# A decoder layer over eight batches: a sine session three slots later, and a norm's last step on another engine

**Profile.** One profiled execution on the slowest core, in us unless ns is written; L12 is line 12 of the kernel. 1 busy time (PEld: TensorE's weight loads), 2 busy tenths in 40 slices (PEclk: granted clock), 3 DMA queues, 4 the chain that ended last, 5 costly groups with the idle time before them and its releaser, 6 DMA issues.

```text
span 1422.1 us, 21411 instructions
## 1 busy us (share of the span) xinstructions
PE 1180.3 (83%) x7586; PEld 496.3 (35%) x7586; DVE 900.1 (63%) x2359; ACT 901.4 (63%) x1023; POOL 439.7 (31%) x506
## 2 busy tenths in 40 slices
PE   6684889888998888889898889988888888989764
PEld 3342333334343343424333243433434243323212
DVE  4728455767567665657566675677666576646655
ACT  5452676685766856676666857568566766666651
POOL 5235113422253222612245122532226122300120
PEclk9797899999999999999999999999999999999886
DMA  6103465565747654485636657476554756688710
GB/s 179 40 1 89 101 177 151 142 181 130 178 127 163 167 152 142 119 202 132 165 110 148 195 127 184 132 159 170 142 148 126 180 139 163 186 207 240 263 46 17
DMA packets 104897, 206.87 MB, mean 145 GB/s; under 512 B 10385, under 2 KB 66321, under 8 KB 104785
## 3 DMA queue, kind: packets, MB, share of 16 engines
q1 hardware_dynamic: 103696, 201.51, 54.6%
q0 software_dynamic: 1088, 3.93, 0.7%
HBM read 184.43 MB, written 20.97 MB: 144 GB/s over the span
## 4 chain that ended last, share of the span: by engine, by line
PE 51%; DVE 22%; ACT 9%; issue 7%; DMA 6%; POOL 3%; SPq 1%; DVEq 0%; ACTq 0%
PE psM L1582 18%; PE psO L1740 10%; PE psM L1593 7%; PE psS L1719 5%; PE psM L1653 5%; ACT ex L846 3%; PE psO L1701 3%; DMA mask_t<-mask_dram 3%; PE psS L1686 3%; ACT ex L838 2%; DMA scratch<-stag 2%; DVE mask_t L1022 2%; POOL y L733 2%; DVE stag L1126 2%; DVE stag L1122 1%
## 5 line engine op out<-in xcount | busy, mean ns | idle before, releaser
L846 ACT ACTIVATE ex<-psS 128x1024 f32<-128x1024 f32 x512 | 507.7, 1025 | 283.8 <-PE psS L1719 282.4
L1740 PE MATMUL psO<-ex,vals 128*17 128x512 f32 x2048 | 279.6, 618 | 17.4 <-issue 8.3
L707 POOL TENSOR_SCALAR_AFFINE_SELECT ex<-ex 128x256 f32<-128x256 f32 (+1 forms) x224 | 111.5, 512 | 513.8 <-ACT ex L838 513.5
L1719 PE MATMUL psS<-q_st,k_st 64*128 64x512 f16 x1024 | 196.7, 396 | 39.0 <-ACT ex L846 37.0
L1022 DVE SCALAR_TENSOR_TENSOR mask_t<-mask_t 128x512 f32<-128x512 f32 x236 | 167.7, 713 | 58.3 <-DMA mask_t<-mask_dram 58.1
L838 ACT ACTIVATE ex<-psS 128x1024 f32<-128x1024 f32 x160 | 162.6, 1023 | 5.1 <-PE psS L1686 4.9
L1719 PEld LDWEIGHTS psS<-q_st,k_st 64*128 64x128 f16 x1024 | 46.3, 93 | 294.4 <-ACT ex L846 150.3
L1593 PE MATMUL psM<-ident,stag 128*128 128x128 f16 x1024 | 79.7, 230 | 64.3 <-DVE stag L1130 29.6
L1145 DVE CAST stag<-psM 128x512 f16<-128x512 f32 x64 | 44.2, 690 | 139.6 <-PE psM L1653 139.6
L1686 PE MATMUL psS<-q_st,k_st 128*128 128x384 f16 (+3 forms) x512 | 98.9, 308 | 24.6 <-ACT ex L838 16.6
L919 ACT ACTIVATE k_st<-psM 128x1024 f16<-128x1024 f16 x64 | 66.0, 1031 | 69.8 <-PE psM L1593 69.0
(11 more groups left out here) (145 smaller groups left out, 1782.7 us busy)
## 6 DMA issues: line engine op xcount, KB each, us to landing
mask_t<-mask_dram SPq DMA_DIRECT2D x236, 512.0 KB, 4.9
scratch<-stag SPq DMA_DIRECT2D x64, 256.0 KB, 3.1
k_st<-scratch SPq DMA_DIRECT2D x128, 128.0 KB, 6.2
q_st<-scratch SPq DMA_DIRECT2D x128, 128.0 KB, 4.0
q_st<-mask_dram SPq DMA_DIRECT2D x10, 512.0 KB, 7.3
k_st<-mask_dram SPq DMA_DIRECT2D x10, 512.0 KB, 6.7
xT<-xT_dram SPq DMA_DIRECT2D x8, 512.0 KB, 7.1
ctxT<-ctxT_dram SPq DMA_DIRECT2D x8, 512.0 KB, 4.7
```

Of the source, the lines that this page charges most:

```text
L707: nc.gpsimd.affine_select(out=view, in_=view, compare_op=ALU.is_ge, fill=0.0, base=0, pattern=[[0, view.shape[1]], [1, P]], channel_multip ...
L846: nc.scalar.activation(ex2(g), pair(b, 2, g)[:, :], ACT.Exp, scale=DH ** -0.5).then_inc(sem["exps2"], 1)
L1719: i = mm(pair(b, 2, n)[:, j * BANK:(j + 1) * BANK], k_st[rows, h, kb * P:(kb + 1) * P], q_st[rows, h, :], start=True, stop=True)
L1740: ins = mm(psO[cross_side(b, q)][32 * stream:32 * stream + VW, :], vals2[:, kb, 2 * q + hh, :], ex2(2 * i + hh)[:, j * BANK:(j + 1) * BANK ...
```

**Old kernel.**

| | before |
|---|---|
| median of 3 runs | 1421.99 us (1421.43 to 1423.16) |
| profiled execution, time | 1423.33 us |
| profiled execution, span | 1422.1 us |
| TensorE (PE) busy | 1180.3 us, 83% |
| ScalarE (ACT) busy | 901.4 us, 63% |
| VectorE (DVE) busy | 900.1 us, 63% |
| GpSimd (POOL) busy | 439.7 us, 31% |
| mean granted TensorE clock | 0.953 |

**Reference program.**

```python
# x: (8, 512, 256), 16 heads of 16; layernorm without weights
def self_attn(x):                      # causal
    q_amp = softplus(x @ Wq_amp.T); k_amp = softplus(x @ Wk_amp.T)       # split in heads
    q_phi = pi * tanh(x @ Wq_phi.T); k_phi = pi * tanh(x @ Wk_phi.T)
    q_amp /= sqrt(mean(q_amp**2, -1) + 1e-6)                             # per head; k_amp alike
    scores = (q_amp*cos(q_phi)) . (k_amp*cos(k_phi)) + (q_amp*sin(q_phi)) . (k_amp*sin(k_phi))
    return softmax(causal(scores / 4 * exp(log_scale))) @ v @ Wo.T
def cross_attn(x, ctx, mask):          # differential: two score maps per head
    a = softmax(q1.k1/4 + mask) - lam * softmax(q2.k2/4 + mask)
    return (rms_norm(a @ v) * rms_scale * 0.2) @ W_o
def ffn(x):                            # the 384 best tokens of 512 get gelu(x @ w_block), the others stay
    ...
x = layernorm(x + self_attn(x)); x = layernorm(x + cross_attn(x, ctx, mask)); x = layernorm(x + ffn(x))
```

**Modification.** The sine session and the rotation move from slots 40 and 41 to 43, the cosines from 42 to 46, and the k projections of the next batch from 41 and 42 to 43 and 44. The self staging moves from 47, 50, 53 and 56 (split) and 49, 52, 55 and 58 (transposes) to 49, 52, 55 and 57, and 51, 54, 57 and 60. The normalisation of the second norm moves from GpSimd to VectorE, one slot behind the statistics; its reciprocal root stays on GpSimd. Turns -2, -1 and 7 have plans of their own, in which the sine session and the staging are as they were.

```diff
-    K2_EARLY: dict = field(default_factory=lambda: {41: 0, 42: 1})
+    K2_EARLY: dict = field(default_factory=lambda: {43: 0, 44: 1})
     Q2_EARLY: dict = field(default_factory=lambda: {45: 0, 51: 1})
...
     V1: tuple = (41, 42)
     RS_AT: int = 40
-    TRIG_AT: int = 40
-    ROTATE_AT: int = 41
-    COS_AT: int = 42
-    SPLIT1_EARLY: dict = field(default_factory=lambda: each(47, 3))
-    T1_EARLY: dict = field(default_factory=lambda: each(49, 3))
+    TRIG_AT: int = 43
+    ROTATE_AT: int = 43
+    COS_AT: int = 46
+    SPLIT1_EARLY: dict = field(default_factory=lambda: {49: 0, 52: 1, 55: 2, 57: 3})
+    T1_EARLY: dict = field(default_factory=lambda: {51: 0, 54: 1, 57: 2, 60: 3})
...
                     if T is not None and n == at.NORM2_AT:
                         if T.n < B - 1:
                             layer_norm_rstd(T, 2)
-                            normalise(T, 2, "x2")
...
-            def last_normalise(b, n, event):
+            def normalise_here(b, n, event):
                 for a in range(TB):
                     wait(dve, b, f"ln{n}_rstd")
                     v.tensor_scalar(y[:, a, :], y[:, a, :], mv[:, n - 1, a, 0:1], rstd[:, n - 1, a:a + 1],
...
-                    if T is not None and T.n == B - 1 and n == at.NORM2_AT:
-                        last_normalise(T, 2, "x2")
+                    if T is not None and n == (at.NORM2_AT if T.n == B - 1 else at.NORM2_AT + 1):
+                        normalise_here(T, 2, "x2")
```

More of the change, by code:

```diff
@@ L1394, in body @@
                     if T is not None and T.n == B - 1 and n == at.NORM3_AT:
-                        last_normalise(T, 3, "out")
+                        normalise_here(T, 3, "out")
                     if A is not None and n == at.ATT1_AT - 1:
```

**Predicted.** TensorE was taken to set the pace. About 2.8 us a turn over six turns gives 17 us, with 0 to 3 us from the norm, less some give-back at the masks: 1406 us, 8 in 10 between 1395 and 1419.

**Outcome.** The kernel now needs 4.1% more time.

| | before | after |
|---|---|---|
| median | 1422.36 us (4 runs) | 1480.99 us (1476.1 to 1484.1, 4 runs) |
| ratio after to before | | 1.0411, 95% interval 1.0391 to 1.0432 |
| span of the profiled execution | 1422.1 us | 1478.6 us |
| TensorE busy | 1180.3 us | 1195.7 us |
| VectorE busy | 900.1 us | 946.3 us |

The kernel became slower by 4.1%. The last line comes from the starts of the first tanh of the sessions (257.98 and 1089.78 us before, 265.05 and 1143.84 us after; the difference divided by 5). Six turns at 9.4 us each make 56 us, the whole difference of the spans.

A forecast was written before the change was run, and what follows sets the result against it.

The forecast's parts named there:

- The wait for the x1T copies goes: At slot 43's transposes: with the cosines behind the copies, TensorE's 2.62 us wait and slow stretch go, some 4 us a turn.
- A new gap behind the session of 1 to 1.5 us: Up to slot 46's scores TensorE has about 9.5 us of work, ScalarE needs about 10.3 us; TensorE waits the difference.
- The later self staging has slack for the rotation: In the later staging slots: the moved rotation was claimed to fit with slack; no size given.
- Four less 1.2 us gained per turn: On TensorE: 4 us of old wait less 1.2 us of new gap, about 2.8 us a turn, six times 17 us.
- The strongest way to the other side: Stores ahead of mask loads in one DMA queue delay scans; TensorE loses 3 to 4 us a turn net: 1427 us.
- The norm on VectorE hardly matters, 0 to 3 us won: The normalisation falls where VectorE idles 3.45 us for the next projection; it hardly costs and gains 0 to 3 us in all.

**Why the prediction was wrong.**

It forecast 1406 us and the kernel took 1480.99. The main cause of the loss is that the rotation on GpSimd now runs at the same time as VectorE's first self split, and that the two engines hold each other up operation by operation. The split lasted 6.9 us (629.56 to 636.44) instead of under 2, TensorE waited 7.0 to 8.3 us for it in each of the six turns, and in the turn looked at its granted clock stood at 0.50 for the 4.7 us behind the wait. With the rotation cut to a thirty-second of its columns, and every wait and slot kept, that wait was at most 1.1 us, a turn took 168.0 us instead of 175.8, and the kernel took 1421.06 us in one run; 10 us of that gain lie ahead of the first of the six turns, where the small rotation helps turns that the change left alone. With the rotation whole, but its four sine products ahead of the four cosine ones, less of it met the split: the wait was 3.9 to 4.3 us and the kernel took 1464.4 us.

Point by point:

- *The wait for the x1T copies goes.* Right. The 2.62 us behind the cosines, present in six turns before, appear in none after. What that wait and its slow stretch had cost, 4 us a turn by the prediction, no run measures by itself.
- *A new gap behind the session of 1 to 1.5 us.* Right in mechanism, too small. TensorE ran out of work as described, waited 1.82 us for the exponential of slot 44 and another 0.53 us for the next. The prediction's own terms, 10.3 us less 9.5, give only 0.8 us. The work it listed took 8.8 us (612.34 to 621.15), as its instructions overlap. In three of the six turns the eight value products behind took 1.86 to 1.91 us instead of 1.05. The two new waits, 2.35 us together, are nearly as long as the wait of 2.62 us that went.
- *The later self staging has slack for the rotation.* This is the step that failed. The first products were ready when the split began: the first cosine product ended at 627.41 and the split began at 629.56. But six more products were still to come, and what they would do to VectorE was put at nothing. Before, the rotation ran while VectorE mostly waited, or copied out of PSUM, and it was over 0.7 us ahead of the split. The slack was not there on TensorE's side either. From the first tanh to the first staged transposes it took 21.5 us, about as long as before (20.9 to 22.6), but TensorE was ready for them after 13.2 to 14.5 us instead of 19.0 to 21.9. Its v projections and x1T transposes had moved ahead of the session, and slots 46 to 50 hold hardly any TensorE work but scores and value products, so they pass at about 1.2 us each (622.97 to 628.90). With the small rotation the 21.5 us became 14.3 in the turn looked at.
- *Four less 1.2 us gained per turn.* Wrong in sign: 9.4 us lost. Of the loss, 7.7 us a turn vanish when the rotation is made small, and even then a turn is 1.7 us longer than before, so the forecast gain shows in no run. The late staging with the session in its old place costs 2.7 us a turn (1434.66 us in all). In the turn looked at, VectorE's fixed order puts the splits of slots 49 and 55 there behind mask scans that wait 1.29 and 2.25 us for their DMA. The 7.7 and the 2.7 us overlap and are not to be added: they come from different arrangements of the session.
- *The strongest way to the other side was late masks holding the self splits, 1427 us.* Late masks do hold splits, with the staging alone late and with the small rotation (a scan waited 2.33 us for its DMA, and TensorE then 2.31 us for the split), and it is the smaller of the two costs. That the k and q stores make the masks late is not shown: with the k stores in their old place the scans waited too, and so did one of 2.43 us ahead of a split before the change. The price does not follow from its own term either: 3 to 4 us a turn more than is won, six times, give 1440 to 1446 us.
- *The norm on VectorE hardly matters, 0 to 3 us won.* Right in sign and somewhat small: with it back on GpSimd the changed kernel took 1485.47 us instead of 1480.99.

The rule for the lock between these two engines stands in the Trainium skill, page "SBUF — State Buffer", section "Who interferes with whom": a VectorE operation with two inputs in SBUF, or a copy or cast in a two-port mode, contends for shared ports with a GpSimd operation that reads SBUF, and of two that want the port pair the one that comes second fully blocks until the first has ended. The trace agrees: casts of 0.25 us take 1.31 us beside a GpSimd multiplication of 1.31 us. The rotation with its sine products first agrees too: the casts were stretched to 1.3 us until GpSimd's last product ended at 626.29 us, and the next subtractions took 0.75 us a pair.

**What to carry to other kernels.**

When work moves in a pipeline, check not only whether its inputs are ready, but also what the engine that can hold it up does in the new place: lay the timelines of VectorE and GpSimd beside each other. Here VectorE's rows had no idle time, and the same instructions took four to five times as long as elsewhere. That was contention and not a wait, and the list of TensorE's waits named only the victim, VectorE, and never GpSimd. Slots are an order and not a time: the five slots ahead of the staged transposes passed in 6 us.

**What the runs showed that was not expected.**

The two engines alternate. Where both had a row of operations ready, VectorE got one operation through per GpSimd operation, however short its own was: a copy of 0.28 us took 1.35 us, a mask scan of 0.68 us took 1.75 us, and GpSimd's products of 1.26 to 1.29 us grew to 1.71 us beside that scan. So the short VectorE operations were stretched most.

TensorE's clock after a short gap differed from turn to turn of the same run. Behind the gap of 1.81 or 1.82 us that follows the session, the eight value products took 1.86 to 1.91 us in three turns of the changed kernel and 1.05 us in the other three; with the small rotation they took 1.91 us in four turns and 1.05 us in two. In one of the slow turns of the changed kernel the granted clock was 0.50 from 624.40 to 627.20. What made the difference stays open. It goes with the two sizes of the long wait: where these products were slow, TensorE came later to the staged transposes and waited 7.0 to 7.3 us for them, and where they were quick 8.3 us.
